# A Macaron block of six stages on one core: the last hidden chunk's down projection contracts over 64 rows instead of 128 zero-padded ones

### What does this kernel compute?

```python
# x: (8, 1024, 256) float32
def _L0_ffn_ref(x, w_gate, w_up, w_down):            # H, I = 256, 704
    def fp4_quant_dequant(x):                        # blocks of 16 along the last dim, max -> 6.0
        ...
    def fp4_linear(x, w):
        return jnp.einsum('bsk,nk->bsn', fp4_quant_dequant(x), fp4_quant_dequant(w))
    gate = fp4_linear(x, w_gate)
    y = fp4_linear(x, w_up)
    h = jax.nn.silu(gate) * y
    return fp4_linear(h, w_down)                     # contraction over I = 704
...
x = x + 0.5 * _L0_ffn_ref(_layernorm(x), ...)        # stage S = 0
x = x + _L0_attn_ref(_layernorm(x), ...)
x = x + 0.5 * _L0_ffn_ref(_layernorm(x), ...)        # stage S = 2
x = x + 0.5 * _L1_ffn_ref(_layernorm(x), ...)
x = x + _L1_attn_ref(_layernorm(x), ...)
x = x + 0.5 * _L1_ffn_ref(_layernorm(x), ...)
```

### What does the change do?

The three matmuls of the sixth chunk take rows 0 to 63 of both operands (all 128 for the other five chunks). The memsets of rows 64 to 127 of WDH and WDL go; the memset of PSUM stays, and HTH and HTL are still copied whole.

```diff
                 for c in range(6):
-                    h = mm3(pe, down, HTH[n % 2][:, c, :], HTL[n % 2][:, c, :], WDH[:, c, :], WDL[:, c, :],
+                    m = 128 if c < 5 else 64
+                    h = mm3(pe, down, HTH[n % 2][0:m, c, :], HTL[n % 2][0:m, c, :], WDH[0:m, c, :], WDL[0:m, c, :],
                             c == 0, c == 5)
                 h.then_inc(s_dn, 1)
...
                     if n == 2:
                         dve.wait_ge(s_wl, 9)
-                        dve.memset(WDH[64:128, 5, :].bitcast(F32), 0.0)
-                        dve.memset(WDL[64:128, 5, :].bitcast(F32), 0.0)
                         dve.memset(PSA[64:128, 3712:3840], 0.0).then_inc(s_hz, 1)
```

### What does the profiler show before the change?

One profiled execution on the slowest core, in us unless ns is written; L12 is line 12 of the kernel. 1 busy time (PEld: TensorE's weight loads), 2 busy tenths in 40 slices (PEclk: granted clock), 3 DMA queues, 4 the chain that ended last, 5 costly groups with the idle time before them and its releaser, 6 DMA issues.

```text
span 2631.2 us, 77988 instructions
## 1 busy us (share of the span) xinstructions
PE 2459.2 (93%) x32232; PEld 2140.1 (81%) x32232; DVE 1867.5 (71%) x4326; ACT 1411.2 (54%) x2345; POOL 1271.3 (48%) x1382
## 2 busy tenths in 40 slices
PE   4999999899999989989998999989999999979999
PEld 3888888788888868878887888878888888858888
DVE  8999898477777789899984666545656565545664
ACT  4555555434343445545554888754454445428886
POOL 5878888512111158878885332212443443453221
PEclk9999999999999999999999999999999999979999
DMA  5000000000000010000000000000000000000001
GB/s 184 1 7 1 1 1 1 1 23 23 23 23 23 23 44 1 1 1 1 1 1 18 1 1 1 1 17 19 18 17 15 17 19 16 19 1 25 33 33 41
DMA packets 67566, 45.97 MB, mean 17 GB/s; under 512 B 13184, under 2 KB 66192, under 8 KB 67216
## 3 DMA queue, kind: packets, MB, share of 16 engines
q1 hardware_dynamic: 67216, 41.00, 5.6%
HBM read 15.78 MB, written 8.40 MB: 9 GB/s over the span
## 4 chain that ended last, share of the span: by engine, by line
PE 63%; issue 15%; POOL 11%; DVE 7%; ACT 4%; DMA 0%; POOLq 0%; SPq 0%; DVEq 0%; ACTq 0%
PE ps L46 10%; PE ps L48 10%; PE ps L47 10%; PE ps L1465 4%; PE ps L1466 4%; PE ps L1482 4%; PE ps L1480 3%; PE ps L612 3%; PE ps L264 3%; PE ps L1014 3%; PE ps L1102 2%; DVE XTL L274 2%; POOL a1pry L2034 2%; POOL a1pry L2036 2%; POOL a1l L2022 2%
## 5 line engine op out<-in xcount | busy, mean ns | idle before, releaser
L1532 DVE TENSOR_TENSOR gHl<-gHf,gHh 128x512 fp32r<-128x512 f32 x256 | 191.2, 747 | 207.6 <-ACT gHh L1509 207.3
L231 POOL TENSOR_SCALAR ve<-mv 128x4 f32<-128x4 f32 x96 | 22.7, 236 | 624.4 <-DVE mv L221 620.3
L46 PE MATMUL ps<-WGH,XTH 128*128 128x512 f32 (+1 forms) x768 | 300.2, 391 | 12.1 <-DVE XTL L274 6.0
L48 PE MATMUL ps<-WGL,XTH 128*128 128x512 f32 (+1 forms) x768 | 290.4, 378 | 0.0
L47 PE MATMUL ps<-WGH,XTL 128*128 128x512 f32 (+1 forms) x768 | 289.6, 377 | 0.0
L786 POOL TENSOR_TENSOR fHTL<-fHTF,fHTH 128x768 fp32r<-128x768 f32 x128 | 236.5, 1848 | 80.1 <-ACT fHTF L672 80.1
L663 ACT ACTIVATE fSG<-ps 128x704 f32<-128x704 f32 x128 | 97.0, 758 | 326.9 <-PE ps L48 326.9
L1480 PE MATMUL ps<-W2T,gHh 128*128 128x256 f32 x1024 | 255.5, 283 | 0.0
L1482 PE MATMUL ps<-W2T,gHl 128*128 128x256 f32 x1024 | 253.0, 281 | 0.0
L46 PE MATMUL ps<-WDH,fHTH 128*128 128x256 f32 x768 | 225.5, 294 | 12.3 <-issue 11.1
L1465 PE MATMUL ps<-XTH,W1T 128*128 128x512 f32 x512 | 205.6, 402 | 21.4 <-DVE XTL L274 18.8
(11 more groups left out here) (239 smaller groups left out, 7103.3 us busy)
## 6 DMA issues: line engine op xcount, KB each, us to landing
X<-in_x SPq DMA_DIRECT2D x16, 512.0 KB, 9.3
a0vp<-a0vt SPq DMA_DIRECT2D x256, 32.0 KB, 2.3
a1vp<-a1vk SPq DMA_DIRECT2D x256, 32.0 KB, 1.9
out<-X SPq DMA_DIRECT2D x16, 512.0 KB, 2.9
tws<-in_w SPq DMA_DIRECT2D x2, 1024.0 KB, 7.7
WN<-in_wgu SPq DMA_DIRECT2D x3, 384.0 KB, 6.4
a0km<-in_wqkv SPq DMA_DIRECT2D x2, 384.0 KB, 3.4
a1pry<-in_aw SPq DMA_DIRECT2D x1, 768.0 KB, 4.5
```

Of the source, the lines that this page charges most:

```text
L46: e.matmul(o, hh, mh, start=first, stop=False)
L48: return e.matmul(o, hh, ml, start=False, stop=last)
L1532: dve.tensor_tensor(Hl[m % 8][:, :], Hf[m % 4][:, :], Hh[m % 8][:, :].bitcast(F32), ALU.subtract).then_inc(s_hl, 1)
```

### How long did it take before?

| what | before |
|---|---|
| time, median of 3 runs | 2638.4 us (2633.2 to 2642.29) |
| time of the profiled execution | 2633.2 us, span 2631.2 us |
| TensorE matmuls (PE) | 2459.2 us busy, 93% of the span |
| TensorE weight loads (PEld) | 2140.1 us, 81% |
| VectorE (DVE) | 1867.5 us, 71% |
| ScalarE (ACT) | 1411.2 us, 54% |
| GpSimd (POOL) | 1271.3 us, 48% |
| chain that ended last | PE 63%, issue 15%, POOL 11%, DVE 7%, ACT 4% |

### Faster or slower?

Slower: a run takes 1.5% more time than it did.

The changed kernel took 2677.99 us (median of 4 runs, 2672.22 to 2679.0) against 2637.19 us before (median of 4 runs, 2633.2 to 2642.29): some 41 us more. The estimated ratio (not exactly the quotient of the medians) is 1.0149, 95% interval 1.0126 to 1.0172. The profiled execution took 2675.49 us, with a span of 2673.5 us.

What follows compares the result with a forecast made beforehand. The prediction took TensorE to bound the two FFN stages. From 2638.4 us it added 26 for the row switches and took off 0.5 for the memsets, giving 2664 us, range 2636 to 2694 us.

Steps and rivals of the forecast that it cites:

- TensorE is the limit in the two FFN stages: In the two Macaron FFN stages TensorE is busy 193.94 of 200 us, so queue changes reach the end nearly in full.
- Halving the rows saves nothing, as the pitch follows the columns: Sixth chunk: all 18 matmuls of a tile remain, each streaming 256 columns at a pitch of 0.11 to 0.12 us.
- The change of rows is what costs, 0.22 us at most each time: Array going from 128 rows to 64 and back, twice a tile: up to 0.22 us a switch, 56 us over 128 tiles.
- the discount: Part of the 0.22 us may be the data type change, so 0.1 us a switch was taken, 26 us in all.
- The place read from the attention: Last attention, 32-row matmuls to a 128-row one: 0.12 us waiting plus 0.10 us unhidden weight load, supposedly without a semaphore between.
- the term for the changes: Switches between 128 and 64 rows in the FFN stages: 0.2 us a tile over 128 tiles, 26 us added.
- VectorE and GpSimd hide none of it: In the FFN stages these engines wait on TensorE, so they hide none of the added switch time.
- The memsets, 0.54 us at best: Two removed memsets of 0.27 us each, once ahead of the first hidden transposes: at best 0.54 us saved.
- The named way to no slowdown: 64-row and 128-row matmuls of the same type follow at the usual pitch: 2637.9 us; chance of within 0.3%: 0.30.

### Why was the prediction right on the direction and short on the size?

The main cause: going from matmuls over 128 rows to matmuls over 64 and back takes TensorE about 0.195 us each time, and this kernel, which TensorE limits, now does it 256 times. The pitches around the narrow matmuls grow by 0.39 us a tile, 50 us in all. Shorter waits ahead of transposes give back 12 us, and the kernel took 41 us more in all (2637.19 to 2677.99 us, ratio 1.0149), some 3 to 11 us of which go with a lower mean granted clock (0.979 against 0.984). With the three narrow matmuls set apart, so that the rows change six times a tile instead of twice, the kernel took 2777.57 us, and each lone narrow matmul lengthened the pitches by the same 0.39 us as three in a row. With the chunk over 96 rows it took 2641.94 us against 2640.87 for the kernel before, no difference.

- **TensorE is the limit in the two FFN stages: right.** They hold 41.6 of the 42.3 us that the span gained; the attention between them took 428.8 us before and 429.4 after.
- **Halving the rows saves nothing, as the pitch follows the columns: right.** From the second narrow matmul to the third the pitch is still 0.12 us. With all 18 down matmuls over 64 rows the kernel was not faster but took 2688.29 us.
- **The change of rows is what costs, 0.22 us at most each time: the mechanism was right, and the size before the discount nearly so.** The place read from the attention (32-row matmuls, then a 128-row one) gave 0.12 us of waiting and 0.10 us of a load not hidden. Here it was 0.10 and 0.11 going in, and 0.08 to 0.09 and 0.10 coming back: 0.195 us, where the forecast put 0.1. (The place isn't free of semaphores, as the forecast had it: the 128-row weight load has one to wait for. Its last update came at 1905.23 us, before the 32-row loads ended at 1905.50, so the reading stands.)
- **The step that missed is the discount.** Part of the 0.22 us was put down to the change of data type at that place, f32 to fp32r, and the term was taken at under half: 26 us. All matmuls around this chunk are fp32r, and the cost was there nearly in full. Undiscounted, the term would have been 56 us against the 50 measured in the pitches. The trace of the kernel before had rows that tell the type's part: f32 transposes of the input over 128 rows run straight into the fp32r down matmuls over 128 rows (below). From the last transpose to the second down matmul it takes 0.230 us (median of 55 places at the full clock), and the usual pitches of the two kinds, 0.109 and 0.118 us, give 0.227. The change of type by itself costs nothing that can be seen there. The forecast of 2664 us came out 14 us short of the measured time, and it was luck that it wasn't further off: the term for the changes was 24 us too small, and the next point took 12 us of that back.
- **"VectorE and GpSimd hide none of it": wrong by about 12 us.** In the two FFN stages the stretches from a last `up` matmul to a first transpose (of the hidden tile or of the input) added up to 11.7 us less than before, and PE's idle time over the whole span fell from 172.0 to 163.2 us. Ahead of the transposes of the hidden tile (L612) the trace counts 46.0 us of idle time in 82 places before, weight loads and matmuls together, 23.7 us in 26 after, and 13.8 us in 16 with six changes of rows a tile. They wait for the transposed tile's sources and for the previous addition to X by VectorE. Before, one such addition ran from 301.69 to 302.10 us and the transposes started at 302.21, 0.31 us behind a matmul of 0.23 us pitch. After, the addition was over at 301.28 and they started at 302.12, the usual 0.23 us behind theirs. The likely reading is that a longer tile gives the slower engines time to be ready, so that this small wait goes; the trace puts it down to "issue", and no run tested it alone.
- **The memsets, 0.54 us at best: of that size.** The first hidden transposes start at 64.01 us instead of 64.74. In the two other kernels without the memsets they started at 64.36 and 64.41, and in the one with 96 rows, which keeps the memsets, at 65.28, so the gain lies between 0.3 and 1.3 us; no time here resolves it.
- **The named way to no slowdown** (narrow and wide matmuls at the usual pitch) is what happens at 96 rows, and not at 64.

The change of type alone, from the trace of the kernel before: four f32 transposes, then fp32r down matmuls, all over 128 rows. Four pitches of 0.109 and one of 0.118 us make 0.55 us, and from 116.98 to 117.54 it is 0.56.

```profile
116.98 0.60 PE L264 MATMUL ps<-ident,fXV 128*128 128x128 f32 x4
117.33 0.36 PE L46 MATMUL ps<-WDH,fHTH 128*128 128x256 f32 x1
117.54 0.27 PE L47 MATMUL ps<-WDH,fHTL 128*128 128x256 f32 x1
```

The rows of the narrow stretch, from the trace of the changed kernel, carry the verdict:

```profile
299.87 0.28 PE L48 MATMUL ps<-WDL,fHTH 128*128 128x256 f32 x1
300.08 0.38 PE L46 MATMUL ps<-WDH,fHTH 64*128 64x256 f32 x1
300.31 0.28 PE L47 MATMUL ps<-WDH,fHTL 64*128 64x256 f32 x1
300.43 0.28 PE L48 MATMUL ps<-WDL,fHTH 64*128 64x256 f32 x1
300.64 0.50 PE L46 MATMUL ps<-WGH,XTH 128*128 128x512 f32 x1
300.97 0.40 PE L47 MATMUL ps<-WGH,XTL 128*128 128x512 f32 x1
```

The pitches 0.21, 0.23, 0.12, 0.21, 0.33 us stand where 0.12, 0.12, 0.12, 0.12, 0.23 are usual.

The Trainium skill, page "TensorEngine Tiling (Array Packing)", section "Key Properties", says: "Changing tiling mode (not just tile) drains the TensorE". Its section "Available Configurations" lists modes of 128, 64 and 32 rows. As far as rows go the trace agrees: the pitches grow at every change between 128 and 64 rows (0.12 to 0.21 us and more), and not at 96 rows, which ran like 128. A change in the number of columns alone does not show in it: the sixth transpose of the hidden tile has 64 columns where the fifth has 128, and the pitch into it is 0.109 us like the ones ahead. Half of the cost measured here is the weight load that no longer runs under the matmul ahead.

### What carries over to other kernels?

Here a remainder chunk was cheaper as zero-padded rows between neighbours that use all 128: the narrow matmuls streamed the same columns at the same pitch, and each change of rows cost 0.195 us. Where narrow matmuls are needed, group them, since it was the number of changes that was paid for and not the number of narrow matmuls. When a place elsewhere in the trace shows the same transition, take its cost whole unless another row tells its parts apart, and look for that row: a discount by guess was this forecast's largest error. A total that meets its forecast isn't yet a check of each term. With six changes a tile the time fitted 0.195 us a change, while in the FFN stages it was 0.18 us net and the rest came from stages that the edit doesn't touch.

### What did the runs show that was not expected?

- 96 rows cost nothing next to 128 (ratio 1.0001, interval 0.9985 to 1.0017), although the profile labels them as a shape of their own (96\*128).
- The return to 128 rows costs as much as the way into 64 (0.195 and 0.20 us by the medians), though one is followed by matmuls of 512 columns and the other by matmuls of 256.
- With all down matmuls over 64 rows the granted clock was lower (mean 0.971 against 0.979 with three), and the kernel 10 us slower than the count of row changes gives. With the three narrow matmuls set apart it was 0.972. What lowered the clock stays open.
